# Score banks as two pairs and one exponential over both: regrouping PSUM in the first attention stage

## The chip, the cores and the metric

One NeuronCore of one Trainium2 chip. The metric is the device time of one execution in microseconds (us), the median of three runs of the kernel before. The profile is that of one of the three.

## The reference

The program computes two layers. In each, a convolution or attention block is followed by a mixture of experts. The change touches the attention of the first layer alone, which is, for each of 8 images with 128 channels and 1024 positions, and for 8 heads of 16 channels:

```python
weight = jnp.einsum('bct,bcs->bts', q, k)
weight = jax.nn.softmax(weight.astype(jnp.float32), axis=-1)
a = jnp.einsum('bts,bcs->bct', weight, v).reshape(b, c, t)
out = jnp.einsum('oc,bct->bot', proj_w, xf + a) + proj_b[None, :, None]
```

Then each token is routed to the best two of 8 experts, in the same stage of the kernel. Layer 1 follows: linear attention over 5x5 convolved q, k and v, a second mixture of experts, and residual sums.

## The kernel before, in words

The program is a row of stages with a barrier behind each. The change is in `attend_and_route_first`, which runs from about 149 us to about 1115 us of the span. It has no scheduler: each engine has its own hand-written list of instructions, and semaphores with constant values tie the lists together. PSUM is one tensor `bank` of 8 banks of 512 fp32 each.

**Steps.** An image is worked through in 32 steps (`e`, `STEPS`). A step takes one chunk of 128 keys, one half of the queries (512) and four of the eight heads. TensorE computes their scores in two score pairs. Score pair `x = 2e + pair` is two matmuls (`u` = 0 and 1, one head each, L663), which stand in different rows of the array and write one bank each. ScalarE takes the exponential of each bank (L741) into `P`, which has 4 slots for score pairs. At the end of step `e` TensorE multiplies the probabilities of step `e-1` with the values and adds them up in bank 4 (`weigh`, L645, four matmuls). Every eighth step an accumulated quarter is done: ScalarE copies it out (L720), VectorE moves its row sums (L893), ScalarE takes their reciprocal as a logarithm and an exponential (L726, L728), and GpSimd divides (L1016).

**Units.** The softmax needs each row's maximum ahead of the scores that use it, so TensorE computes coarse scores of the next image and of later heads of this one (`take_max`, L561), and VectorE reduces each bank of 512 to one maximum (`reduce`, L796). There are 128 such units an image. They are issued in pairs, two units that stand in different rows of the array, and the wait for free banks stands ahead of the first of a pair. Eight more units an image do the projection of the image before (`proj`, 2), its transposes (`turn`, 2), its router logits, the ranks of its tokens, and the transposes of the negated maxima (`rows`, 2). `STEP_OF` spreads the 72 groups (64 pairs and 8 single units) evenly over 32 steps: steps 0, 4, 8, 12, 16, 20 and 24 have three pairs each, step 28 two pairs and a `rows` unit, most others two pairs. In the text "step e=4" is the fifth step of an image; the images are 0 to 7.

**Order on TensorE in a step** (`body`, L647 to L680): score pair 0; the first group of units; score pair 1; the rest of the groups; `weigh` of the step before. So in a step of two pairs: scores, pair, scores, pair, weigh. In a step of three pairs: scores, pair, scores, pair, pair, weigh. TensorE's list is strictly in this order, so a wait in it holds all that stands behind.

**Banks before.** Scores rotate through three banks (0, 1, 2), one score matmul at a time. A score pair needs the exponentials up to the first half of the score pair ahead of it. Units rotate through four banks (3, 5, 6, 7). A unit pair with numbers i and i+1 needs the units up to i-3 reduced.

**The first pass.** Ahead of image 0's steps, `first` runs 40 unit pairs with nothing else on TensorE. **The tail.** In the last image there are no units of a next image, so that from step 14 on TensorE has scores and `weigh` alone (and the ranks once, in step 22). **The routing chains.** On VectorE the routing of the image before runs as small operations, each of which waits for the last: `weigh_experts` behind step 16's reduces, `choose_best` behind step 17's, `choose_second` behind step 19's.

## Time and profile before

| what | us |
|---|---|
| median of the three runs | 2307.84 |
| the three runs | 2303.77, 2307.84, 2324.61 |
| the profiled execution: own time | 2324.61 |
| the profiled execution: span | 2322.8 |
| attention stage within the span, about | 149 to 1115 |
| TensorE busy, whole span | 1881.9 |
| VectorE busy | 1420.2 |
| ScalarE busy | 1140.8 |
| exponentials L741, 1024 of them | 555.1 |
| reduces L796, 1024 of them | 638.9 |

The span runs from the first to the last instruction; the own time has 1.8 us more around it. The profiled execution is the longest of the three. TensorE's granted clock is either 1.0 (2.4 GHz) or 0.5 (1.2 GHz) at any moment; a figure between is a mean over a stretch. "Busy" of a matmul is modelled and contains overlap, so that the starts of instructions are better to reckon with than their lengths.

### The profile page before, as it was taken

Reading aid. Unit: us, or ns where it says so; the run is one execution under the profiler, and the core shown is the slowest. Engines: PE = TensorE matmul, PEld = TensorE weight load, DVE = VectorE, ACT = ScalarE, POOL = GpSimd, SP = SyncE. Lnnn points to the kernel's source line nnn. Section 1 sums busy time; section 2 is a strip of 40 time slices with the busy share of each in tenths; the row PEclk is TensorE's granted clock in tenths of the full one; section 3 lists DMA queues with packets and bytes.
Section 4 is the critical chain, followed back from the end, with each engine's and each line's share of the span. In section 5 each row is a group of like instructions: output and inputs, shape, how many; then the busy total and the mean of one; then the engine's idle time right before and its main releaser. Section 6 shows DMA issues by size and latency. Waiting matters only on the chain. (4 is left out here: it accounts for less than half of the span.)

```text
span 2322.8 us, 41479 instructions
## 1 busy us (share of the span) xinstructions
PE 1881.9 (81%) x13306; PEld 1076.1 (46%) x13307; DVE 1420.2 (61%) x3146; ACT 1140.8 (49%) x2178; POOL 728.7 (31%) x845
## 2 busy tenths in 40 slices
PE   5858888888888888888769997897649994599994
PEld 2422222223232323221348776555436662499993
DVE  4767788887878788760326665771434665244454
ACT  4612766776667666565224443442115543244443
POOL 1120003333333415143325555000000667355551
PEclk9965998999899989685779999999979886699996
DMA  4944222313231323010233333421200142233326
GB/s 161 278 175 73 28 47 29 65 29 65 29 65 29 65 29 65 1 37 27 81 96 100 99 100 87 146 99 50 56 20 28 61 134 81 66 94 91 87 77 226
DMA packets 126338, 184.36 MB, mean 79 GB/s; under 512 B 43312, under 2 KB 87600, under 8 KB 123888
## 3 DMA queue, kind: packets, MB, share of 16 engines
q1 hardware_dynamic: 107760, 142.57, 24.3%
q0 software_dynamic: 18432, 39.88, 5.1%
q8 instruction: 87, 1.43, 0.3%
q14 instruction: 59, 0.48, 0.1%
HBM read 99.04 MB, written 73.20 MB: 74 GB/s over the span
## 5 line engine op out<-in xcount | busy, mean ns | idle before, releaser
L741 ACT ACTIVATE P<-bank 128x512 f32<-128x512 f32 x1024 | 555.1, 594 | 333.3 <-PE bank L663 312.4
L796 DVE TENSOR_REDUCE mx<-bank 128x1 f32<-128x512 f32 x1024 | 638.9, 685 | 104.7 <-PE bank L561 100.4
L663 PE MATMUL bank<-qs,ks 50*128 50x512 f32 x1024 | 284.6, 553 | 126.5 <-ACT P L741 126.5
L1307 POOL DMA_INDIRECT results<-yo,places x284 | 274.0, 965 | 284.1 <-DVE yo L1297 237.9
L663 PEld LDWEIGHTS bank<-qs,ks 50*128 50x128 f32 x1024 | 105.3, 203 | 491.8 <-ACT P L741 422.2
L645 PE MATMUL bank<-P,vt 128*32 128x512 f32 x2048 | 317.7, 697 | 0.0
L1223 PE MATMUL bank<-xt,up 128*128 128x256 f32 x1136 | 276.8, 387 | 4.0 <-DVE xt L1274 1.4
L561 PE MATMUL bank<-ks,qs 48*128 48x512 f32 x1024 | 241.5, 470 | 33.7 <-DVE mx L796 29.1
L2306 POOL DMA_INDIRECT dispatched<-planes,places x128 | 124.3, 971 | 418.8 <-DVE stats L2150 356.3
L1223 PEld LDWEIGHTS bank<-xt,up 128*128 128x128 f32 x1136 | 208.1, 193 | 32.2 <-issue 5.0
L1254 ACT ACTIVATE hidden<-bank,rec 128x256 f32<-128x256 f32 x284 | 125.4, 473 | 146.5 <-PE bank L1223 146.5
L1016 POOL TENSOR_TENSOR a<-o,den 128x512 f32<-128x512 f32 x32 | 40.7, 1271 | 443.8 <-ACT den L728 443.8
L561 PEld LDWEIGHTS bank<-ks,qs 48*128 48x128 f32 x1024 | 109.4, 211 | 84.8 <-DVE mx L796 82.1
L1292 DVE TENSOR_TENSOR y<-bank,rec 128x256 f32<-128x256 f32 x142 | 60.3, 424 | 131.3 <-PE bank L1232 131.3
L1232 PE MATMUL bank<-planes,hidden 128*128 x1136 | 138.6, 275 | 0.7 <-DVE y L1292 0.7
L1066 POOL DMA_INDIRECT dispatched<-outgoing,places x128 | 123.8, 967 | 45.2 <-issue 40.1
L1232 PEld LDWEIGHTS bank<-planes,hidden 128*128 128x128 f32 x1136 | 132.6, 192 | 1.0 <-issue 0.9
L1259 ACT ACTIVATE gate<-bank,rec 128x256 f32<-128x256 f32 x142 | 67.2, 473 | 109.7 <-PE bank L1223 109.6
L1734 PE MATMUL bank<-planes,bands 32*32 32x248 f32 (+2 forms) x3840 | 85.7, 395 | 43.3 <-issue 28.2
L1755 DVE STREAM_TRANSPOSE planes<-out 128x1024 f32<-128x1024 f32 x24 | 43.6, 1895 | 99.9 <-ACT out L1747 99.9
L1286 DVE SCALAR_TENSOR_TENSOR hidden<-bank,rec,gate 128x256 f32<-128x256 f32 x142 | 68.6, 484 | 41.8 <-ACT gate L1259 30.5
L1206 PE MATMUL bank<-weights,xr 128*128 128x128 f32 x284 | 55.7, 279 | 47.3 <-DMA xr<-dispatched 47.3
(294 smaller groups left out, 2505.2 us busy)
## 6 DMA issues: line engine op xcount, KB each, us to landing
xr<-dispatched SPq DMA_DIRECT2D x142, 130.0 KB
qk_parts<-parts SPq DMA_DIRECT2D x16, 1024.0 KB, 7.2
qs<-qk_parts SPq DMA_DIRECT2D x84, 128.0 KB
ks<-qk_parts SPq DMA_DIRECT2D x84, 128.0 KB
v_turned<-vt SPq DMA_DIRECT2D x8, 1024.0 KB, 4.5
vt<-v_turned SPq DMA_DIRECT2D x8, 1024.0 KB
bands<-results SPq DMA_DIRECT2D x32, 256.0 KB, 4.0
y<-results SPq DMA_DIRECT2D x32, 256.0 KB
```

What stands on the lines that cost most here:

```text
L561: pe.matmul(bank[:, slot, :], qs[par][rows, pair, c * C:(c + 1) * C].bitcast(F32R), ks[par][rows, pair, half * HALF:(half + 1) * HALF].bit ...
L645: ins = pe.matmul(bank[32 * j:32 * j + 32, 4, :], vt[:, par, s, head * VH:(head + 1) * VH], P[:, (2 * e + j // 2) % SLOTS, j % 2 * HALF:(j ...
L663: ins = pe.matmul(bank[:, (b * SCORES + 2 * x + u) % 3, :], ks[par][rows_of, 2 * g + pair, s * C:(s + 1) * C].bitcast(F32R), qs[par][rows_ ...
L741: act.activation(P[:, x % SLOTS, u * HALF:(u + 1) * HALF], bank[:, (b * SCORES + 2 * x + u) % 3, :], ACT.Exp).then_inc(probs_ready, 1)
L796: dve.tensor_reduce(mx[:, row, half:half + 1], bank[:, slot, :], AX.X, ALU.max).then_inc(unit_freed, 1)
L1066: pool.indirect_dma_start(xd_dram, bass.IndirectOffsetOnAxis(places[:, q, k:k + 1], 0), outgoing[:, q, k, :], None).then_inc(sent, 16)
L1223: ins = pe.matmul(bank[:, 2 + f, 0:SLOT], up[:, p, f * C:(f + 1) * C], xt[:, p, :], start=True, stop=True)
L1232: ins = pe.matmul(bank[:, 6 + p, q * C:(q + 1) * C], hidden[:, p, f, q * C:(q + 1) * C], weights(e, W2 + f * C), start=(f == 0), stop=(f = ...
L1254: act.activation(hidden[:, p, f, :], bank[:, 2 + f, 0:SLOT], ACT.Gelu, bias=rec[:, r, f:f + 1]).then_inc(h_ready, 1)
L1307: pool.indirect_dma_start(yd_dram, bass.IndirectOffsetOnAxis(places[:, p, q:q + 1], 0), yo[:, p, q, :], None).then_inc(sent[p], 16)
L1734: ins = pe.matmul(sums[:, :, y0:y1], bands[rows, m * TAPS + dy, :], plane[:, :, y0 + dy - PAD:y1 + dy - PAD], start=(dy == DY_ORDER[0]), s ...
L2306: pool.indirect_dma_start(xd_dram, bass.IndirectOffsetOnAxis(places[:, p, q, k:k + 1], 0), rows[p][:, q, k, :], None).then_inc(sent[p], 16)
```

## The change

1. Scores get four banks (0 to 3) in two fixed couples: the score pair with `pair` = 0 writes banks 0 and 1, that with `pair` = 1 banks 2 and 3. A score pair now needs the exponentials of the score pair two ahead of it, no longer the first half of the one directly ahead.
2. ScalarE takes both banks of a score pair with one exponential of 128x1024 where it took two of 128x512. So 512 exponentials stand where 1024 stood, and the counts on `probs_ready` halve.
3. Units get three banks (5, 6, 7) where they had four. A pair i, i+1 now needs the units up to i-2 reduced; a single unit i needs those up to i-3, where it needed i-4.
4. The router's centring matmul goes to bank 3, where it went to bank 0 (once in the stage).

```diff
 first():
-    needed = index + (1 if kind == "max" else 0) - 3
+    needed = index + (1 if kind == "max" else 0) - 2
     if needed > 0:
         pe.wait_ge(unit_freed, needed)
 weigh():
-    pe.wait_ge(probs_ready, b * SCORES + 4 * e + 4)
+    pe.wait_ge(probs_ready, b * 2 * STEPS + 2 * e + 2)
 body() of TensorE:
-    pe.wait_ge(probs_ready, max(b * SCORES + 2 * x - 1, 0))
+    pe.wait_ge(probs_ready, b * 2 * STEPS + (x - 1 if prev else max(x - 1, 0)))
     for u in range(2):
-        ins = pe.matmul(bank[:, (b * SCORES + 2 * x + u) % 3, :], ...
+        ins = pe.matmul(bank[:, 2 * pair + u, :], ...
     for index, (kind, k) in ...:
-        slot = UNIT_BANKS[index % 4]
+        slot = 5 + index % 3
         if kind != "max":
-            pe.wait_ge(unit_freed, base + max(index - 3, 0))
+            pe.wait_ge(unit_freed, base + max(index - 2, 0))
         elif k % 2 == 0:
-            pe.wait_ge(unit_freed, base + max(index - 2, 0))
+            pe.wait_ge(unit_freed, base + max(index - 1, 0))
 body() of ScalarE:
-    for u in range(2):
-        act.activation(P[:, x % SLOTS, u * HALF:(u + 1) * HALF], bank[:, (b * SCORES + 2 * x + u) % 3, :],
-                       ACT.Exp).then_inc(probs_ready, 1)
+    act.activation(P[:, x % SLOTS, :], bank[:, 2 * pair:2 * pair + 2, :]
+                   .rearrange("p a t -> p (a t)"), ACT.Exp).then_inc(probs_ready, 1)
```

No matmul and no reduce is added, removed or put elsewhere in its engine's list. Only ScalarE's list changes in its rows. At the beginning of the stage (image 0) it reads before, with the copy of an accumulated quarter (`o`) and the reciprocal of its sums (`den`) between the exponentials (`P`):

```order
L741 ACTIVATE P<-bank 128x512 x36
L720 ACTIVATE o<-bank 128x512
L741 ACTIVATE P<-bank 128x512 x8
L726 ACTIVATE den<-den 128x512
L728 ACTIVATE den<-den 128x512
L741 ACTIVATE P<-bank 128x512 x24
```

and the same place now:

```order
L738 ACTIVATE P<-bank 128x1024 x18
L718 ACTIVATE o<-bank 128x512
L738 ACTIVATE P<-bank 128x1024 x4
L724 ACTIVATE den<-den 128x512
L726 ACTIVATE den<-den 128x512
L738 ACTIVATE P<-bank 128x1024 x12
```

Each two rows of 512 have become one of 1024, and what stands between them is where it was.

## Rows read from the trace of the kernel before

**Rows 1.** The page's groups: the reduces: busy, mean ns, idle before and what ended it.

```profile
L796 DVE TENSOR_REDUCE mx<-bank 128x1 f32<-128x512 f32 x1024 | 638.9, 685 | 104.7 <-PE bank L561 100.4
```

**Rows 2.** Timeline, a step of two pairs: start, length, engine, idle before and releaser.

```profile
641.76 0.50 PE L663 MATMUL bank<-qs,ks 50*128 50x512 f32 x2
642.10 0.39 PE L561 MATMUL bank<-ks,qs 48*128 48x512 f32 x2
...
642.53 2.55 DVE L796 TENSOR_REDUCE mx<-bank 128x1 f32<-128x512 f32 x4 [0.36 <-PE bank L561]
643.01 0.51 PE L663 MATMUL bank<-qs,ks 50*128 50x512 f32 x2 [0.52 <-ACT P L741]
...
643.69 1.06 PE L645 MATMUL bank<-P,vt 128*32 128x512 f32 x8
644.68 0.50 PE L663 MATMUL bank<-qs,ks 50*128 50x512 f32 x2
```

**Rows 3.** Timeline, ScalarE in the same step.

```profile
642.37 2.28 ACT L741 ACTIVATE P<-bank 128x512 f32<-128x512 f32 x4 [0.63 <-PE bank L663]
```

**Rows 4.** Timeline, a step of three pairs (step e=4 of image 4).

```profile
657.70 0.50 PE L663 MATMUL bank<-qs,ks 50*128 50x512 f32 x2
...
659.82 0.19 PEld L561 LDWEIGHTS bank<-ks,qs 48*128 48x128 f32 x2 [0.57 <-DVE mx L796]
660.25 0.16 PEld L645 LDWEIGHTS bank<-P,vt 128*32 128x32 f32 x8 [0.24 <-ACT P L741]
...
661.25 0.50 PE L663 MATMUL bank<-qs,ks 50*128 50x512 f32 x2
```

**Rows 5.** Timeline, a unit pair that waited for a reduce, and the reduce behind it.

```profile
645.13 0.51 PE L561 MATMUL bank<-ks,qs 48*128 48x512 f32 x2
...
645.67 3.08 DVE L796 TENSOR_REDUCE mx<-bank 128x1 f32<-128x512 f32 x5 [0.59 <-PE bank L561]
```

**Rows 6.** Timeline, VectorE alone, steps 16 to 20 of image 4: reduces.

```profile
703.74 1.28 DVE L796 TENSOR_REDUCE mx<-bank 128x1 f32<-128x512 f32 x2
...
705.95 2.48 DVE L796 TENSOR_REDUCE mx<-bank 128x1 f32<-128x512 f32 x4
...
710.43 4.85 DVE L796 TENSOR_REDUCE mx<-bank 128x1 f32<-128x512 f32 x8
...
716.73 3.63 DVE L796 TENSOR_REDUCE mx<-bank 128x1 f32<-128x512 f32 x6
```

**Rows 7.** Timeline, TensorE alone: scores behind the reciprocals, and in step 6.

```profile
656.03 0.51 PE L663 MATMUL bank<-qs,ks 50*128 50x512 f32 x2 [0.95 <-ACT P L741]
...
665.41 0.49 PE L663 MATMUL bank<-qs,ks 50*128 50x512 f32 x2 [0.52 <-ACT P L741]
```

**Rows 8.** Timeline, three pairs of the first pass.

```profile
160.41 3.06 DVE L796 TENSOR_REDUCE mx<-bank 128x1 f32<-128x512 f32 x5
...
161.74 0.79 PE L561 MATMUL bank<-ks,qs 48*128 48x512 f32 x2 [0.40 <-DVE mx L796]
```

**Rows 9.** Timeline, a step of the tail (image 7).

```profile
1060.57 0.79 PE L663 MATMUL bank<-qs,ks 50*128 50x512 f32 x2
...
1062.12 0.79 PE L663 MATMUL bank<-qs,ks 50*128 50x512 f32 x2 [0.75 <-ACT P L741]
...
1064.70 0.80 PE L663 MATMUL bank<-qs,ks 50*128 50x512 f32 x2
```

**Rows 10.** Windows, images 2 and 6: length, busy of five engines, clock, DMA.

```profile
423.50:532.20 108.70, 90.08 (x561) 30.86 (x561) 91.67 (x179) 76.33 (x145) 37.95 (x53) 0.98 0.28 50
...
867.00:988.00 121.00, 104.83 (x561) 34.39 (x561) 92.31 (x179) 76.51 (x144) 37.75 (x53) 0.83 0.15 32
```

**Rows 11.** Windows: the first pass, and the tail.

```profile
149.00:189.00 40.00, 25.77 (x68) 9.63 (x68) 39.36 (x66) 0.00 (x0) 6.75 (x2) 0.50 0.09 27
...
1044.00:1112.00 68.00, 55.74 (x209) 13.33 (x205) 3.19 (x13) 39.45 (x74) 26.73 (x39) 0.50 0.12 36
```

**Rows 12.** The nearest row to the new exponential: another stage, PSUM to SBUF.

```profile
L1747 ACT ACTIVATE out<-bank 128x1024 f32<-128x1024 f32 x24 | 24.3, 1023 | 107.8 <-PE bank L1734 78.3 <-DVE planes L1755 29.6
```

More of the change, by code:

```diff
@@ L423, in attend_and_route_first @@
     CHOICE, RANK = 14, 10
-    UNIT_BANKS = (3, 5, 6, 7)
-    SCORES = 4 * STEPS
     def chunk(b, q):
@@ L602, in first @@
             def first():
-                pe.matmul(bank[:, 0, 0:E], w["centre"], w["moe0_router"], start=True, stop=True).then_inc(centred_router, 1)
+                pe.matmul(bank[:, 3, 0:E], w["centre"], w["moe0_router"], start=True, stop=True).then_inc(centred_router, 1)
                 for index, (kind, k) in enumerate(FIRST_UNITS):
                     if kind != "max" or k % 2 == 0:
-                        needed = index + (1 if kind == "max" else 0) - 3
+                        needed = index + (1 if kind == "max" else 0) - 2
                         if needed > 0:
@@ L609, in first @@
                     if kind == "max":
-                        take_max(0, 0, k, UNIT_BANKS[index % 4])
+                        take_max(0, 0, k, 5 + index % 3)
                     else:
-                        rows(0, 0, UNIT_BANKS[index % 4])
+                        rows(0, 0, 5 + index % 3)
                 pe.wait_ge(router_ready, 1)
@@ L658, in body @@
                             pe.wait_ge(rows_loaded, (2 * b + g + 1) * SHIFTS)
-                        pe.wait_ge(probs_ready, max(b * SCORES + 2 * x - 1, 0))
+                        pe.wait_ge(probs_ready, b * 2 * STEPS + (x - 1 if prev else max(x - 1, 0)))
                         for u in range(2):
                             rows_of = slice(u * ROWS, u * ROWS + KM)
-                            ins = pe.matmul(bank[:, (b * SCORES + 2 * x + u) % 3, :], ks[par][rows_of, 2 * g + pair, s * C:(s + 1) * C].bitcast(F32R),
+                            ins = pe.matmul(bank[:, 2 * pair + u, :], ks[par][rows_of, 2 * g + pair, s * C:(s + 1) * C].bitcast(F32R),
                                             qs[par][rows_of, 2 * g + pair, n * HALF:(n + 1) * HALF].bitcast(F32R), start=True, stop=True)
@@ L898, in first @@
                 dve.wait_ge(centred_router, 1)
-                dve.tensor_copy(router[:], bank[:, 0, 0:E]).then_inc(router_ready, 1)
+                dve.tensor_copy(router[:], bank[:, 3, 0:E]).then_inc(router_ready, 1)
                 for unit, (kind, k) in enumerate(FIRST_UNITS):
                     if kind == "max":
-                        reduce(k, UNIT_BANKS[unit % 4], unit + 1)
+                        reduce(k, 5 + unit % 3, unit + 1)
                     else:
-                        rows(0, 0, UNIT_BANKS[unit % 4], unit + 1)
+                        rows(0, 0, 5 + unit % 3, unit + 1)
             def body(b, before, par, base, prev, more):
@@ L909, in body @@
                     for index, (kind, k) in units_at(e, units):
-                        slot, filled = UNIT_BANKS[index % 4], base + index + 1
+                        slot, filled = 5 + index % 3, base + index + 1
                         if kind == "max":
```

## The prediction

> **What bounds the kernel now.** I read the windows of the images first, then the page's groups, and then the timeline of single steps, as this stage is one pattern repeated. The windows show that an image takes 108.7 us where the clock is full nearly throughout, and up to 121.0 us where it is not, with the same counts of instructions [rows 10]. In the 108.7 us VectorE is busy 91.67, TensorE 90.08 by modelled lengths, ScalarE 76.33. So none is at its end, and the steps must be set by waits between engines. The reader should see in the timeline which waits they are.
>
> A step of two pairs goes round in 2.92 us (641.76 to 644.68) [rows 2]. From its start: scores at 641.76; ScalarE begins on them at 642.37 (0.61) [rows 3]; the second score pair starts at 643.01, 0.64 later, and had waited 0.52 us for ScalarE, since its first bank is one of three and the exponential in the way takes a quarter of 2.28 = 0.57 us; then comes a unit pair and `weigh` at 643.69 (0.68), and the next scores 0.99 behind it. The sum is 0.61 + 0.64 + 0.68 + 0.99 = 2.92. VectorE is not in this chain: its four reduces take 2.55 us, and it idles 0.36 us [rows 2].
>
> Two other waits appear. In a step of three pairs (657.70 to 661.25, 3.55 us) the third pair's weights waited 0.57 us for a reduce [rows 4]. In steps 16 to 20 VectorE runs without a gap, reduces and routing chains in turn [rows 6], and sets the pace.
>
> **The change, part by part.**
>
> *Scores in two couples of banks.* The 0.52 us wait goes. TensorE's own work in a step of two pairs is then scores 0.34 (641.76 to 642.10), and about as much for each of the second scores and the two unit pairs, and 0.99 for `weigh`: 4 x 0.34 + 0.99 = 2.35 us. That would be the pace if nothing were late next. Something is.
>
> *Units in three banks.* The second unit pair of a step now needs the first reduce of the first pair, where it needed only reduces of the step before. Let that reduce start at time 0. It takes 0.68 us (mean 0.685) [rows 1], and 0.05 us later TensorE's weights start. I take 0.73 for both. A pair that waited is followed by `weigh` 0.43 us later (659.82 to 660.25) [rows 4], against 0.34 without the wait. Then 0.99 to the next scores, 0.34 to the next unit pair, and 0.43 from there to its first reduce (642.10 to 642.53) [rows 2]. The sum is 0.73 + 0.43 + 0.99 + 0.34 + 0.43 = 2.92 us. **The new chain is as long as the old one.** VectorE's own 2.55 us don't reach it. I cost a step of two pairs at 0. What is hidden is the freed wait; it would show only if the banks were free sooner.
>
> In a step of three pairs the wait comes twice. From the weights of the second pair to its first reduce are 0.54 us (645.13 to 645.67) [rows 5], and then 0.73 again, so 1.27 more: 2.92 + 1.27 = 4.19 us against 3.55 [rows 4], +0.64. Steps 0, 4, 8, 12 and 24 are such: 5 x 0.64 = +3.2 us an image. Step 28, with `rows` in it, waits for both reduces of its pair where it needed one less: +0.2.
>
> Steps 16 to 20 begin and end with reduces. Before, there are 13.0 us from 703.74 to 716.73 [rows 6], in which VectorE has no gap. The gaps between rows 6's reduces are the chains: 705.95 - 705.02 = 0.93 us behind step 16, 710.43 - 708.43 = 2.0 us behind step 17 (with the row sums L893), 716.73 - 715.28 = 1.45 us behind step 19. Now VectorE can't run the eight reduces of steps 18 and 19 in one row (4.85 us): step 18 takes the new chain's 2.92, and step 19 has 1.27 to its second pair and 1.28 for that, together 5.47, +0.6. Steps 16 and 17 have the same gaps ahead of their last pairs, most of which their chains hid: +0.3 for both. Step 20 then has three pairs and none of them in hand, +0.8. I take +1.7 for the five steps. A row sum's shuffle (0.6 us) behind steps 1 and 25 now delays the next reduce by 0.2 each: +0.4.
>
> What an image gets back: the reciprocals behind steps 2 and 26 held the second scores 0.95 us instead of 0.52 [rows 7], now ScalarE's slack holds them: 2 x 0.43 = -0.9. Where no unit pair follows the freed wait, it is gained: step 6 (665.41, 0.52 [rows 7], now behind it a projection) -0.55, and by the same wait step 13 -0.5, step 22 -0.4, step 10 -0.2, small ones -0.2. Together -2.75.
>
> An image at full clock: 3.2 + 0.2 + 1.7 + 0.4 - 2.75 = +2.75 us. Six whole images (1 to 6): +16.5. Image 0 has no routing and begins at half clock: I take +2. Image 7 up to step 13: +1.
>
> *The first pass.* It runs at half clock [rows 11], and VectorE is its bound: 5 reduces in 3.06 us, so one in 0.60 [rows 8]. The pair at 161.74 waited for the third reduce ahead, and takes 0.79 us and 0.04 to the reduce it feeds. Now it waits for the second ahead. From that reduce's end to its own reduce are 0.05 + 0.79 + 0.04 = 0.88 us, but VectorE has only one reduce left, with 0.52 us to run. So 0.36 us of gap in each of 40 pairs: +14.5 us. At full clock it would be 0.59 against 0.52: +3 us. I take 14.5, as the clock is 0.50 in the row.
>
> *The tail.* Steps 14 to 31 of image 7 have no unit pairs, so nothing takes the freed wait's place. They run at half clock [rows 11] and take 4.13 us (1060.57 to 1064.70), of which the second scores waited 0.75 us [rows 9]. Without it, and with its weights loaded ahead: 0.6 + 0.6 + 1.9 = 3.1 us. With step 13, 19 x 1.03 = -19.5 us.
>
> *The wide exponential.* No row shows it in this stage. From above it is bounded by two of the old ones without overlap, 2 x 0.57 to 2 x 0.6 = 1.2 us, from below by half of four, 1.0. The nearest row, another 128x1024 out of PSUM, has 1.02 [rows 12]. I take that. A step has 2.04 us of it, 2.4 at the upper bound, under 2.9 and 3.1 alike: cost 0 at either bound, hidden behind TensorE. If that cover went (a tail at full clock), it would be the bound. The moved centring matmul: 0, it runs once.
>
> *The clock.* The same instructions took 108.7 us at a mean granted clock of 0.98 and 121.0 at 0.83 [rows 10]: the clock is what tells images apart. The change makes TensorE's idle stretches longer in steps of three pairs (2.69 us of work, 5 x 0.34 + 0.99, in 4.19 us instead of 3.55) and behind the chains of steps 17 and 19. The bounds: nothing more, or every image like image 6. The six images took 678 us together; six of 121.0 are 726, +48. I take a tenth of that for each of two images more, +9.5, nearer to the lower bound because 18 of the 32 steps keep their length and their work.
>
> **Sum.** 16.5 + 2 + 1 + 14.5 - 19.5 + 9.5 = +24 us. Against the profiled execution's 2324.6 us that is 2348.6. That one was the longest of three, 16.8 over the median, and I carry the difference to the median: 2307.8 + 24 = 2332 us.
>
> **The rivals.**
>
> *The clock falls more often.* The same waits, but most images run like image 6. For it: TensorE's share of work in a step of three pairs falls from 0.76 to 0.64. Against it: steps of two pairs keep theirs. Price: the sum without the clock's term is +14.5, and with 48 it is +62.5, 2370 us. The Trainium skill, TensorE: Matmul & The Clock Gate, section on the second failure mode of the clock gate (psum-queue depth-cycling), says that a TensorE which idles in short bits while it cycles through banks swings between its two clocks. By that rule this rival would be the outcome. The trace agrees in so far as image 6 is at 0.83 and image 2 at 0.98 with the same instructions [rows 10].
>
> *The tail goes back to full clock.* TensorE then has no idle time in the tail at half clock, where it idled 0.75 of 4.13 us [rows 9]. At 2.4 GHz a tail step would be ScalarE's 2.04 to 2.1, so 19 x 2.0 = -38.5 in place of -19.5, and with no other clock loss the sum is -4.5: 2303 us, no change. Against it: TensorE was busy 55.74 of the tail's 68 us, 0.82, and the clock stayed at 0.50 all the while [rows 11].
>
> *Faster: three banks are enough.* The freed wait is gained in full. It is decided in one place: whether the second unit pair's weights, asked for 0.34 us behind the second scores, find their bank free. If reduces run early enough, a step of two pairs falls to VectorE's 2.55 us, and nothing is lost in those of three. 18 such steps x 0.37 = -6.7 an image, with the -2.75 about -9.4; x 7 = -66, and the tail's -19.5: 2222 us. For it: VectorE idles 104.7 us in front of reduces, 100.4 of them for TensorE [rows 1]. Against it: the pair behind three banks can't start before 0.73 us into the first reduce, and that is 0.5 us later than TensorE gets there.
>
> *Nothing is changed that counts.* All small terms cancel (first pass at full clock, tail as forecast): within 1%, some 2312 us.
>
> **How the numbers follow.** The forecast has 0.42; its own range is 2315 to 2350, and a little over half of it lies above 2331, where 1% more than before begins (1% is about what a measurement of this kernel can tell from no change). The clock rival has 0.22, the tail at full clock 0.18, faster 0.08, nothing 0.10. Slower by over 1%: 0.22 + 0.25 = 0.47. Faster by over 1%: 0.08, and 0.06 of the tail's. Same: the rest, 0.39. The range leaves out the faster rival and the far end of the clock's: 2293 to 2372 us.
>
> **What would show it.** Right: in the first pass at half clock a pair takes 1.56 us where it took 1.20; steps of two pairs stay at 2.9 us, but the wait has moved from the second scores to the second unit pair, with a reduce as its releaser; steps of three pairs take 4.2; tail steps take 3.1; ScalarE's 512 exponentials take 1.02 each. Wrong: steps of two pairs at 2.6 or below (then three banks are enough), steps of three pairs still at 3.55, or a granted clock per image far from 0.92, either way, which would outweigh the rest.

## The result, and the profile after

The median of the changed kernel is 2387.26 us (2371.07 to 2409.18, four runs), that of the kernel before beside it 2305.81 us. The ratio is 1.0328 [1.0242, 1.0416]: slower, by 81.5 us, and outside the range. A ratio leaves out runs in a slow state, which here means over 1.5% above the fastest run of the same kernel, as the one of 2409.18 us is.

The profiled execution took 2361.93 us, with a span of 2360.0 us, against a span of 2322.8 before: +37.2 us. The rest of the 81.5 lies in which executions were profiled: before's was 18.8 us over its median, and this one is 25.3 us under its own. The other runs of the changed kernel had a lower mean granted clock (2371.07 us at 0.869, 2383.03 at 0.862, 2391.48 at 0.857, 2409.18 at 0.854, against 0.874 in the profiled one).

The page's groups of the changed kernel (busy, mean ns, idle before, and what ended it):

```profile
L793 DVE TENSOR_REDUCE mx<-bank 128x1 f32<-128x512 f32 x1024 | 658.5, 687 | 153.1 <-PE bank L559 149.7
L738 ACT ACTIVATE P<-bank 128x1024 f32<-128x1024 f32 x512 | 497.6, 1022 | 390.5 <-PE bank L661 389.6
L559 PE MATMUL bank<-ks,qs 48*128 48x512 f32 x1024 | 269.5, 523 | 188.0 <-DVE mx L793 187.9
L661 PE MATMUL bank<-qs,ks 50*128 50x512 f32 x1024 | 261.4, 509 | 4.9 <-ACT P L738 4.9
```

The scores (L661) wait for ScalarE 4.9 us in all; the units (L559) wait 188.0 us for reduces. The wait has moved from one engine to the other, and VectorE's idle time grew from 104.7 us [rows 1] to 153.1. The exponential of 1024 takes 1022 ns, as the other stage's does [rows 12].

The timeline of TensorE in the changed kernel, image 4: a step of two pairs, then one of three (start, length, and the idle time before with what ended it):

```profile
700.54 0.50 PE L661 MATMUL bank<-qs,ks 50*128 50x512 f32 x2
700.88 0.40 PE L559 MATMUL bank<-ks,qs 48*128 48x512 f32 x2
701.11 0.39 PE L661 MATMUL bank<-qs,ks 50*128 50x512 f32 x2
702.21 0.50 PE L559 MATMUL bank<-ks,qs 48*128 48x512 f32 x2 [0.71 <-DVE mx L793]
702.65 1.06 PE L643 MATMUL bank<-P,vt 128*32 128x512 f32 x8
703.64 0.49 PE L661 MATMUL bank<-qs,ks 50*128 50x512 f32 x2
...
706.59 0.50 PE L661 MATMUL bank<-qs,ks 50*128 50x512 f32 x2
706.92 0.40 PE L559 MATMUL bank<-ks,qs 48*128 48x512 f32 x2
707.16 0.39 PE L661 MATMUL bank<-qs,ks 50*128 50x512 f32 x2
708.10 0.50 PE L559 MATMUL bank<-ks,qs 48*128 48x512 f32 x2 [0.55 <-DVE mx L793]
709.38 0.70 PE L559 MATMUL bank<-ks,qs 48*128 48x512 f32 x2 [0.78 <-DVE mx L793]
710.02 1.93 PE L643 MATMUL bank<-P,vt 128*32 128x512 f32 x8
711.88 0.79 PE L661 MATMUL bank<-qs,ks 50*128 50x512 f32 x2
```

The second scores start 0.57 us behind the first (700.54 to 701.11) where it was 1.25 (641.76 to 643.01) [rows 2]. The second unit pair then waits 0.71 us for a reduce. In the step of three pairs there are two such waits, 0.55 and 0.78 us, and behind the second something else is seen: `weigh` (four matmuls of the program, eight records) takes 1.93 us where it took 1.06, and scores take 0.79 where they took 0.50. TensorE has fallen to its lower level (1.2 GHz) inside this step. It then takes 5.29 us (706.59 to 711.88), where a step of three pairs at full clock takes 4.2.

The windows of the changed kernel: the first pass, images 1 to 6, and a part of the tail (length, busy of five engines, granted clock, DMA):

```profile
149.00:205.00 56.00, 27.78 (x71) 9.91 (x69) 45.59 (x72) 0.00 (x0) 6.88 (x4) 0.50 0.06 19
320.80:444.10 123.30, 102.39 (x561) 35.95 (x563) 94.27 (x179) 69.61 (x81) 22.22 (x37) 0.85 0.20 35
444.10:567.30 123.20, 101.35 (x561) 35.71 (x561) 94.25 (x179) 69.68 (x80) 37.85 (x53) 0.86 0.24 44
567.30:693.80 126.50, 106.95 (x561) 37.39 (x563) 94.29 (x179) 69.67 (x81) 37.58 (x53) 0.81 0.24 43
693.80:812.50 118.70, 96.84 (x561) 34.41 (x561) 94.21 (x179) 69.48 (x81) 37.70 (x53) 0.90 0.25 46
812.50:935.60 123.10, 101.66 (x561) 35.67 (x561) 94.12 (x179) 69.66 (x80) 37.60 (x53) 0.86 0.25 44
935.60:1054.50 118.90, 95.74 (x561) 33.98 (x563) 94.10 (x179) 69.55 (x81) 37.77 (x53) 0.91 0.16 32
1090.00:1144.00 54.00, 48.48 (x328) 16.04 (x320) 18.25 (x57) 47.80 (x58) 25.85 (x40) 1.00 0.16 49
```

No image runs at 0.98 any more, as image 2 did before [rows 10]; all six lie between 0.81 and 0.91. The tail has gone the other way: 0.50 before [rows 11], 1.00 now.

Where the time went, from the stage's timeline (image by image, from the start of its first scores to that of the next one's):

| part | before | after | difference |
|---|---|---|---|
| start of image 0 (first pass ahead of it) | 197.6 | 212.8 | +15.1 |
| image 0 | 112.2 | 107.4 | -4.8 |
| images 1 to 6 | 677.6 | 733.7 | +56.1 |
| image 7, to its last scores | 124.2 | 89.1 | -35.1 |
| what comes behind | 1211.2 | 1217.0 | +5.9 |
| span | 2322.8 | 2360.0 | +37.2 |

The +56.1 can be split. Take each of the 32 steps at the shortest that it has in any of images 1 to 6, which for nearly all of them is its length at full clock: they add up to 107.7 us before and 111.6 us after. So the waits themselves are 6 x 3.9 = 23 us, and 33 us are the lower clock. Step 19 before and steps 20 and 21 after never run wholly at full clock, so the split is an estimate; with the 0.5 us that step 21 is longer put to the clock, it is 20 and 36 us. The clock's own records say the same: in images 1 to 6 TensorE spent 99 us at 1.2 GHz before and 198 us after.

The last row has a cause of its own. The last division, on GpSimd, starts 7.3 us behind the last scores' start before and 13.9 us behind it after, because the shorter tail leaves GpSimd with more of its list of dispatches (L1063) to work off. Its timeline, first before (last scores at 1111.7), then after (at 1143.0):

```profile
1119.02 1.26 POOL L1016 TENSOR_TENSOR a<-o,den 128x512 f32<-128x512 f32 x1 [3.35 <-ACT den L728]
...
1155.90 0.96 POOL L1063 DMA_INDIRECT dispatched<-outgoing,places  x1 [0.30 <-issue]
1156.88 1.27 POOL L1013 TENSOR_TENSOR a<-o,den 128x512 f32<-128x512 f32 x1
```

### The profile page after: what moved, and what is told of

It is laid out like the page before. It is cut to its first block and busy times, and to the rows that moved or that the text cites. A ratio compares the mean times of both kernels' runs of the same rounds, so it can differ in the third digit from the quotient of the medians.

```text
span 2360.0 us, 40967 instructions
## 1 busy us (share of the span) xinstructions
PE 1877.7 (80%) x13306; PEld 1093.6 (46%) x13307; DVE 1441.9 (61%) x3146; ACT 1084.6 (46%) x1666; POOL 728.8 (31%) x845
## 5 line engine op out<-in xcount | busy, mean ns | idle before, releaser
L793 DVE TENSOR_REDUCE mx<-bank 128x1 f32<-128x512 f32 x1024 | 658.5, 687 | 153.1 <-PE bank L559 149.7
L738 ACT ACTIVATE P<-bank 128x1024 f32<-128x1024 f32 x512 | 497.6, 1022 | 390.5 <-PE bank L661 389.6
L559 PE MATMUL bank<-ks,qs 48*128 48x512 f32 x1024 | 269.5, 523 | 188.0 <-DVE mx L793 187.9
L661 PE MATMUL bank<-qs,ks 50*128 50x512 f32 x1024 | 261.4, 509 | 4.9 <-ACT P L738 4.9
L559 PEld LDWEIGHTS bank<-ks,qs 48*128 48x128 f32 x1024 | 111.7, 215 | 321.3 <-DVE mx L793 321.3
L661 PEld LDWEIGHTS bank<-qs,ks 50*128 50x128 f32 x1024 | 108.8, 210 | 283.6 <-issue 144.3
L1063 POOL DMA_INDIRECT dispatched<-outgoing,places x128 | 123.8, 967 | 45.2 <-issue 41.0
L1731 PE MATMUL bank<-planes,bands 32*32 32x240 f32 (+2 forms) x3840 | 85.9, 395 | 41.9 <-issue 25.4
```

Source lines behind the costliest of these rows:

```text
L559: pe.matmul(bank[:, slot, :], qs[par][rows, pair, c * C:(c + 1) * C].bitcast(F32R), ks[par][rows, pair, half * HALF:(half + 1) * HALF].bit ...
L661: ins = pe.matmul(bank[:, 2 * pair + u, :], ks[par][rows_of, 2 * g + pair, s * C:(s + 1) * C].bitcast(F32R), qs[par][rows_of, 2 * g + pair ...
L738: act.activation(P[:, x % SLOTS, :], bank[:, 2 * pair:2 * pair + 2, :] .rearrange("p a t -> p (a t)"), ACT.Exp).then_inc(probs_ready, 1)
L793: dve.tensor_reduce(mx[:, row, half:half + 1], bank[:, slot, :], AX.X, ALU.max).then_inc(unit_freed, 1)
L1063: pool.indirect_dma_start(xd_dram, bass.IndirectOffsetOnAxis(places[:, q, k:k + 1], 0), outgoing[:, q, k, :], None).then_inc(sent, 16)
L1731: ins = pe.matmul(sums[:, :, y0:y1], bands[rows, m * TAPS + dy, :], plane[:, :, y0 + dy - PAD:y1 + dy - PAD], start=(dy == DY_ORDER[0]), s ...
```

## The experiments

**Units alone, and the exponentials' width.** The first kernel is the one before with three unit banks, scores and exponentials as they were:

```diff
-    UNIT_BANKS = (3, 5, 6, 7)
+    UNIT_BANKS = (5, 6, 7)
-    slot = UNIT_BANKS[index % 4]
+    slot = UNIT_BANKS[index % 3]
-                pe.wait_ge(unit_freed, base + max(index - 2, 0))
+                pe.wait_ge(unit_freed, base + max(index - 1, 0))
```

> The kernel before, with the units alone moved from four banks to three; scores keep their three banks and the exponentials their 512. Theory (three unit banks cost idle TensorE time in steps of three pairs, and the clock falls for it): first pass 1.56 us a pair instead of 1.20 (+15 us), steps of three pairs about 4.2 us instead of 3.55, steps of two pairs still 2.9, the tail still 4.1 if at half clock, none of the new kernel's gains; 2380 to 2420 us. Rival (the units are harmless, the score couples or the wide exponential cost): 2306 us within 1%.

The second is the changed kernel with two exponentials of 512 where it has one of 1024 (its banks kept, and its waits on `probs_ready` with all counts doubled):

```diff
-    act.activation(P[:, x % SLOTS, :], bank[:, 2 * pair:2 * pair + 2, :]..., ACT.Exp)
+    for u in range(2):
+        act.activation(P[:, x % SLOTS, u * HALF:(u + 1) * HALF], bank[:, 2 * pair + u, :], ACT.Exp)
```

> The new kernel with its exponentials cut back to two of 128x512 for each score pair; banks as in the new kernel. Theory: ScalarE is hidden in either form, 2.3 against 2.04 us in steps of 2.9 or more, so the time is that of the new kernel, 2387 us within 1%, except that tail steps at full clock take about 2.3 us instead of 2.0 (up to +6 us). Rival (the wide exponential holds two banks until its end and costs): 20 us or more below the new kernel.

Units alone: 2430.54 us, ratio 1.0614 [1.0508, 1.0719]. The narrow form: 2406.55 us, ratio 1.0507 [1.0425, 1.059]. TensorE's timeline with three unit banks alone, a step of three pairs:

```profile
645.92 0.50 PE L663 MATMUL bank<-qs,ks 50*128 50x512 f32 x2
...
647.17 0.50 PE L663 MATMUL bank<-qs,ks 50*128 50x512 f32 x2 [0.51 <-ACT P L741]
...
648.71 0.51 PE L561 MATMUL bank<-ks,qs 48*128 48x512 f32 x2 [0.78 <-DVE mx L796]
...
650.14 0.50 PE L663 MATMUL bank<-qs,ks 50*128 50x512 f32 x2
```

It takes 4.22 us with both waits in it, the old one for ScalarE (0.51) and the new one for the reduce (0.78). So three unit banks set this step's length. The time is 10 us above the expected range of 2380 to 2420. It is above that of the whole change too: the three unit banks are the loss, and the other half of the change gives some of it back, 43 us by the medians (2430.54 to 2387.26). In the profiled executions 39 us of the difference are in image 7, most of them in the tail, where this kernel's steps take 2.7 us up to step 17 and 4.1 us at half clock behind it, and the changed kernel's 1.8 to 2.3 us.

The narrow form fell within the 1% that was expected. The width hides in the steps of the images: at full clock they are as long with narrow exponentials (the shortest steps add up to 112.0 us, against 111.6). Yet the narrow kernel is 19 us longer by the medians, and its ratio, 1.0507 against 1.0328, is higher. In its profiled execution images 1 to 6 spent 304 us at 1.2 GHz, where the changed kernel's spent 198. So in time the wide exponential may be worth something after all, by way of the clock; how it would do that is not shown.

**The first pass back in four banks.** The changed kernel, with the first pass alone (and the centring matmul, in bank 0) as before:

```diff
-    needed = index + (1 if kind == "max" else 0) - 2
+    needed = index + (1 if kind == "max" else 0) - 3
-    take_max(0, 0, k, 5 + index % 3)
+    take_max(0, 0, k, (3, 5, 6, 7)[index % 4])
```

> The new kernel with the units of the first pass alone back in four banks (3, 5, 6, 7), where no scores are computed yet; the router's centring in bank 0 as before. Theory: a pair of the first pass takes 1.20 us again instead of 1.56, the step stage is unchanged: 15 us less than the new kernel, 2372 us within the clock's noise. Rival (first pass hidden or bound by something else): as the new kernel, 2387.

2372.02 us, ratio 1.0382 [1.0317, 1.0447]; image 0 begins at 195.3 us instead of 212.8. By the medians that is the 15 us expected, but the ratio to the kernel before is no lower than the changed kernel's 1.0328. In the profiled execution image 0 then took 123.5 us where it had taken 107.4, with 69 us of it at 1.2 GHz against 22, so that the gain was gone again. The first pass is worth 15 us at most; the larger loss is elsewhere.

**Is it the clock? TensorE's idle time filled.** To keep every wait and change only what TensorE does in it, a tile of zeros is multiplied into the sums of bank 4, which are open at those places, and so changes no result:

```diff
+    nothing = sb("nothing", [C, 32], F32)
+    def fill(times):
+        for _ in range(times):
+            for j in range(4):
+                pe.matmul(bank[32 * j:32 * j + 32, 4, 0:256], nothing[:], w.all[:, 0:256], start=False, stop=False)
 body(), ahead of a unit pair:
+    if pair and kind == "max" and k % 2 == 0 and e % 8 != 1 and (prev or e) and (len(now) > 4 or e == 18):
+        fill({18: 4, 20: 3}.get(e, 1) if prev and index == now[first_half(now)][0] else 1)
```

This stands in the steps of three pairs, in step 28, and, with four fillings each, in steps 18 and 20.

> The new kernel with idle TensorE time filled: ahead of the unit pairs that wait in steps of three pairs, and ahead of step 18's second pair, TensorE multiplies a zero tile and adds it to the open sums in bank 4 (256 columns, about 0.43 us a filling; 4 in step 18, 3 in step 20). It changes no result. Theory (idle stretches let the clock fall): steps of three pairs stay near 4.2 us and no longer 5.3 to 6.2, half-clock time in images 1 to 6 falls to less than half, 2340 to 2365 us. Rival (the clock's falls have another cause): as many half-clock stretches as in the new kernel, 2387 us or more.

2298.78 us (2293.72 to 2309.08, ten runs), ratio to the kernel before 1.0045 [1.0019, 1.0071]. That is 88 us less than the changed kernel by the medians, 2.8% by the ratios, and 56 us in the profiled executions (2305.47 against 2361.93), and more than was expected of it, with 84 needless matmuls added in each image (168 records: 729 where there were 561). TensorE in the same step 4 of image 4, with its filling (L618):

```profile
673.47 0.49 PE L668 MATMUL bank<-qs,ks 50*128 50x512 f32 x2
...
674.37 0.64 PE L618 MATMUL bank<-weights,nothing 128*32 128x256 f32 x8
674.99 0.50 PE L560 MATMUL bank<-ks,qs 48*128 48x512 f32 x2
675.42 0.64 PE L618 MATMUL bank<-weights,nothing 128*32 128x256 f32 x8
676.27 0.49 PE L560 MATMUL bank<-ks,qs 48*128 48x512 f32 x2 [0.21 <-DVE mx L802]
676.69 1.06 PE L650 MATMUL bank<-P,vt 128*32 128x512 f32 x8
677.69 0.49 PE L668 MATMUL bank<-qs,ks 50*128 50x512 f32 x2
```

and the windows of images 2 and 6:

```profile
435.30:548.00 112.70, 100.20 (x729) 36.22 (x731) 94.06 (x179) 69.42 (x81) 37.89 (x53) 0.98 0.28 48
...
886.00:998.60 112.60, 100.07 (x729) 36.10 (x731) 94.06 (x179) 69.38 (x80) 37.76 (x53) 0.98 0.17 34
```

The step is 4.22 us long (673.47 to 677.69), as without the filling at full clock, and the reduces still end the waits. But every image is now at 0.97 or 0.98 and takes 112.6 to 113.8 us; the six together take 677.1 us, where they took 733.7, and spend 24 us at 1.2 GHz where they spent 198. The waits are all there, and what the clock cost on top is gone.

That the six images now take what they took in the kernel before (677.6) doesn't mean that the waits are free: the kernel before had 99 us at 1.2 GHz of its own. What is left at the lower clock here lies in steps 11 and 12 of each image. The fall in step 11 stands behind no wait and no filling, but behind the router's logits, which TensorE runs there (L629). In image 2, where `weigh` takes 1.93 us again:

```profile
475.47 1.95 PE L629 MATMUL bank<-router,X 128*128 128x8 f32 x16
...
478.34 1.93 PE L650 MATMUL bank<-P,vt 128*32 128x512 f32 x8
```

The filling in steps of three pairs only, steps 18 and 20 left alone:

```diff
-    ... and (len(now) > 4 or e == 18):
-        fill({18: 4, 20: 3}.get(e, 1) if prev and index == now[first_half(now)][0] else 1)
+    ... and len(now) > 4 and e not in (18, 20):
+        fill(1)
```

> The new kernel with fillings only in steps of three pairs other than 20 (and in step 28), none in steps 18 and 20. Theory (both kinds of idle stretch let the clock fall): half of what all fillings brought, steps 0, 4, 8, 12, 16 and 24 stay at 4.2 to 4.5, while steps 18 to 22 run partly at half clock as in the new kernel; 2320 to 2350 us. Rival A (only the routing chains matter): 2380 us. Rival B (only steps of three pairs matter): 2300 us.

And all places as first, but with 16 columns for 256 in each filling matmul:

```diff
-    pe.matmul(bank[32 * j:32 * j + 32, 4, 0:256], nothing[:], w.all[:, 0:256], ...)
+    pe.matmul(bank[32 * j:32 * j + 32, 4, 0:16], nothing[:], w.all[:, 0:16], ...)
```

> The new kernel with the fillings of e3_filler at the same places and in the same number, but of 16 columns each instead of 256, so that nearly nothing is streamed. It changes no result. Theory (it is TensorE's streaming that holds the clock up): the clock falls as in the new kernel, 2370 to 2400 us. Rival (any instruction, or the moved waits, holds it up): near 2299 us as with 256 columns.

Pairs only: 2334.79 us, ratio 1.0149 [1.0073, 1.0225], as expected. Steps 0, 4 and 8 keep 4.2 to 4.5 us, and the clock falls in steps 18 to 22, as it did in the kernel before. So, by the medians, the two kinds of idle time count for 52 and 36 us of the 88. Thin filling: 2345.49 us, ratio 1.0173 [1.0088, 1.0258]. A thin one is 0.26 us of TensorE instead of 0.64:

```profile
705.19 0.26 PE L618 MATMUL bank<-weights,nothing 128*32 128x16 f32 x8
```

It recovers 42 of the 88 us by the medians, and 14 of the 56 in the profiled executions, where images 1 to 6 still spend 157 us at 1.2 GHz. The two expectations had it at either end and not in between.

**The same on the side of the kernel before.** Filled in steps 18 to 20 and in the tail:

```diff
+    if pair and not more and e > 12 and e % 8 != 1:
+        fill(1)
+    if prev and kind == "max" and k % 2 == 0 and (e, pair) in ((18, 1), (19, 0), (19, 1), (20, 1)):
+        fill({(19, 0): 2}.get((e, pair), 1))
```

> The kernel before with fillings (a zero tile times 256 columns added to bank 4) in four waits of steps 18 to 20, and ahead of the second scores in each step of the tail. It changes no result. Theory (idle stretches let the clock fall in the old kernel too): images 1 to 6 take about 108.5 us each instead of 108.7 to 121.0 (-25 us), and the tail runs at full clock at 2.6 us a step instead of 4.1 (-29 us); 2255 to 2275 us. Rival (the old kernel's stretches at half clock have another cause): as before, 2305 us or more.

2270.96 us (2265.25 to 2295.55, five runs), ratio 0.9873 [0.9795, 0.995], within what was expected. Its windows, the tail and image 2:

```profile
1044.00:1082.00 38.00, 33.39 (x277) 9.51 (x279) 1.52 (x7) 32.10 (x61) 15.94 (x26) 1.00 0.07 22
400.00:508.80 108.80, 92.08 (x609) 31.32 (x607) 91.69 (x180) 76.31 (x144) 37.95 (x53) 1.00 0.27 49
```

Images 2 to 5 take 108.7 to 109.0 us, and a tail step 2.7 us at full clock. In the profiled execution image 0 ran at the lower clock for 88 us from its start and took 127.4 us, so even this kernel has such time left.

The two filled kernels give the fairest comparison of the change itself, as both have nearly all of images 1 to 6 at full clock (24 and 20 us at 1.2 GHz). The change still loses: 2298.78 against 2270.96 us, or ratios of 1.0045 against 0.9873, whose intervals lie apart. Images 1 to 6 take 677.1 us against 660.3, so their waits cost 16.8 us by this measure, where the shortest steps gave 20 to 23; the fillings of the kernel before lengthen its images by up to 0.8 us each, so that 16.8 is rather too little.

**A shorter chain by splitting `weigh`.** The kernel before, where `weigh` comes in two halves of 256 columns, one behind each score pair, so that no unit pair stands behind all of it:

```diff
-    def weigh(b, par, e):
+    def weigh(b, par, e, part):
+        first, end = (0, HALF) if s == 0 else (part * HALF // 2, (part + 1) * HALF // 2)
-        ins = pe.matmul(bank[32 * j:32 * j + 32, 4, :], ...
+        ins = pe.matmul(bank[32 * j:32 * j + 32, 4, first:end], ...
```

> The kernel before, banks and exponentials unchanged, with weigh cut in two halves of 256 columns: the first half behind the first score pair and its units, the second at the step's end (only the first of each eight is left whole). Theory (the chain scores, exponential, second scores, weigh sets a step of two pairs): half of weigh moves under the wait for the exponential, 0.61 + 0.64 + 0.68 + 0.5 = 2.45, and VectorE's 2.55 us become the bound; tail steps 3.1 to 3.3 us at half clock; 18 x 0.37 x 7 and 20 more: 2240 to 2260 us. Rival (another wait stands close behind the chain): 2300 us.

The changed kernel with the same edit:

> The new kernel with weigh cut in two in the same way. Theory (the chain first reduce, second unit pair, weigh, next scores sets its steps): half of weigh moves under the wait for the reduce, so the second pair asks for its bank as it comes free, and weigh's second half is 0.5 shorter; steps of two pairs 2.45 to 2.55 us, of three pairs about 3.7 instead of 4.2, and TensorE idles less, so that the clock falls less often; 2220 to 2280 us. Rival (three banks stay the bound in themselves): steps of two pairs at 2.9, 2370 us or more.

Before, split: 2309.3 us, ratio 1.0036 [0.9985, 1.0086]. After, split: 2415.47 us, the median of 2372.09, 2411.34, 2419.6 and 2441.32. Both expectations missed, and by the same thing. The steps do fall, to 2.5 us for two pairs and 3.1 for three in the first kernel, 2.6 and 3.8 in the second, and images 2, 3 and 6 of the first take 106.6 to 106.9 us. But the clock is low for longer: images 1 to 6 spend 246 us at 1.2 GHz in the first (99 without the split), and 491 us in the second (198). Windows of images 2 and 4 of the kernel before, split:

```profile
419.10:525.70 106.60, 99.65 (x783) 37.40 (x781) 91.07 (x179) 76.27 (x145) 37.94 (x53) 0.90 0.29 51
632.30:752.20 119.90, 113.47 (x783) 41.33 (x783) 91.56 (x180) 76.42 (x144) 37.61 (x53) 0.77 0.25 46
```

Two more tell how much of that is idle time. The split kernel before, with the filling in steps 0, 11 and 18 to 20:

```diff
+    if (prev or e) and kind == "max" and k % 2 == 0 and (e, pair) in {(18, 1): 1, (19, 0): 2, (19, 1): 1, (20, 1): 1, (11, 1): 1, (0, 0): 1}:
+        fill(...)
```

> The kernel with weigh cut in two (e4_split_before) plus fillings ahead of unit pairs in steps 0, 11, 18, 19 and 20. It changes no result. Theory (weigh in halves does shorten the steps to 2.5 us, and only the clock took that back): with the idle stretches filled the images stay at full clock, 95 to 105 us each, and the time falls to 2230 to 2260 us. Rival (short matmuls of 256 columns leave the clock low in themselves, filled or not): half-clock stretches stay as long as in e4_split_before, 2290 us or more.

and the same without steps 0 and 11:

> As e10_split_fill, without the fillings in steps 0 and 11, so that they stand in steps 18, 19 and 20 alone. It changes no result. Theory (a filling in step 11, where TensorE has no idle time, lengthens that step and helps no clock, as e11 and e12 showed): step 11 takes 3.6 to 5.1 us instead of 4.3 to 6.8, 5 to 10 us less: 2249 to 2256 us. Rival (those two fillings did keep the clock up): 2265 to 2290 us.

2259.35 us, ratio 0.9771 [0.9685, 0.9856], just within what was expected, and 2258.59 us, ratio 0.9838 [0.9784, 0.9891], between its two expectations; one run of the latter took 5137 us and stands apart. Images 1 to 6 spend 85 and 68 us at 1.2 GHz, where the split alone left 246. Image 2 of the first of them:

```profile
403.00:505.20 102.20, 96.85 (x851) 37.23 (x852) 90.67 (x180) 76.21 (x144) 37.94 (x53) 1.00 0.30 53
```

These are the shortest kernels of the study, some 2% under the kernel before and 5% under the changed one, and the fillings in steps 0 and 11 bring nothing that shows. Last, the changed kernel with both edits, halves of `weigh` and the first filling:

> The new kernel with weigh in halves (e5_split_after) and with the fillings of e3_filler. It changes no result. Theory A (the low clock of e5 is entered through the same idle stretches): filled, the images run at full clock at 2.6 us a step of two pairs, 100 to 106 us each, 2240 to 2270 us. Theory B (halves of 256 columns keep the clock low in themselves): images of 125 to 140 us as in e5, 2370 us or more.

2343.57 us, ratio 1.016 [1.0047, 1.0272], between the two theories: 72 us under the median of the split changed kernel and 29 under its fastest run, and 45 us above the filled one with `weigh` whole. Its steps of three pairs grew from 3.8 to 4.6 us, and steps 11 and 12 still run at the lower clock in most images, up to step 15 in some, and parts of steps 17 and 18.

**Filling the first pass.** Both filled kernels were also given fillings in the second half of the first pass, and in step 11; the changed one had its four banks there again.

```diff
+    if kind == "max" and k % 2 == 0 and index > 40:
+        for j in range(4):
+            pe.matmul(bank[32 * j:32 * j + 32, 4, 0:256], nothing[:], w.all[:, 0:256], start=True, stop=True)
```

> The new kernel with fillings in its steps of three pairs, in step 11 and behind the chains, the first pass in four banks, and fillings in the second half of the first pass. It changes no result. Theory: the fillings' gain (about 88 us) and the first pass's 15 us add up, and image 0 starts at full clock (another 5 to 10 us): 2270 to 2290 us. Rival (they are the same time counted twice): 2299 us as with the fillings alone.

> The kernel before with the fillings of e8_filler_before, one more in step 11, and fillings in the second half of the first pass, so that image 0 begins at full clock. It changes no result. Theory: image 0 takes 102 to 108 us instead of 112 to 127 (5 to 15 us), step 11's falls go: 2250 to 2265 us. Rival (the first pass keeps the clock low whatever is filled in): 2271 us as with e8_filler_before.

2303.42 us, ratio 0.9991 [0.9953, 1.0028], and 2306.14 us, ratio 0.9988 [0.9942, 1.0035]: both theories missed, and only the rival of the first, 2299 us, came near. The window of the first pass of the second:

```profile
149.00:200.00 51.00, 40.90 (x188) 13.06 (x187) 43.53 (x72) 0.00 (x0) 7.44 (x4) 0.50 0.07 21
```

The clock stayed at 0.50, so the fillings only stood in the way: image 0 began at 209.5 us in the first kernel (195.3 with four banks and no filling) and at 208.5 in the second (197.6 before), and step 11, 4.0 us before, took 4.7 to 6.6 us. These two do not make up the whole 35 us between the second kernel and the filled kernel before; the rest stays open.

## Why the prediction was wrong

**The step that failed is the clock's term**, "a tenth of that for each of two images more, +9.5, nearer to the lower bound because 18 of the 32 steps keep their length and their work". In the profiled execution it was 33 us over images 1 to 6 (36 with step 21's share put to it, 39 if the waits are taken from the two filled kernels), and the runs around the median have a lower clock still. The reason given was of the wrong kind. It set shares of work in whole steps beside each other (0.76 to 0.64 in a step of three pairs, unchanged in one of two), but a fall of the clock is set off at one place, and its cost is paid in every step until the clock is back: step 4 above falls behind its second wait, and the next scores still run at half clock. In the kernel before, falls began at steps 11 or 18 to 20 alone; in the changed one they begin also at steps 0, 4, 12, 16 and 24, which are steps of three pairs that the change had made 0.67 to 0.70 us longer. The filled kernel shows that the clock's fall is the cost and no mere companion of the waits, as it keeps the waits and returns the time. The prediction's own sign of being wrong, a granted clock per image far from 0.92, came: 0.81 to 0.91.

**Term by term, in the profiled executions:**

| term | forecast | measured |
|---|---|---|
| waits, images 1 to 6 | +16.5 | +23 (17 to 23) |
| the clock, images 1 to 6 | +9.5 | +33 (33 to 39) |
| image 0 | +2 | -4.8 |
| first pass | +14.5 | +15.1 |
| image 7 with the tail | +1 - 19.5 | -35.1 |
| behind the last scores | not in the sum | +5.9 |
| sum | +24 | +37.2 |

The clock's term was 23 us too small, and the tail's gain 17 us too small. These two errors work against each other, and that is luck: without it the profiled execution would not have come within 14 us of the 2348.6 forecast for it.

- Steps of two pairs, 2.92 us with the wait moved to the second unit pair: held (2.9; 188.0 us of waits for reduces, 4.9 for exponentials).
- Steps of three pairs, 4.19 us: held (4.2), and the experiment with units alone puts it on the three banks.
- An image at full clock, +2.75 us: +3.9 by the shortest steps, +2.8 by the two filled kernels. Step 28 went from 3.3 to 3.5 us as said, step 6 from 5.5 to 4.7 and step 22 from 2.9 to 2.4, a little more than said. The gain behind the reciprocals (0.40 for 0.43) and the loss behind the row sums (0.18 for 0.2) held.
- First pass, +14.5 us: +15.1. A pair takes 1.57 us where 1.56 was forecast.

The timeline of the changed kernel's first pass, whose reduces now come in twos with 0.28 us between:

```profile
160.47 1.29 DVE L793 TENSOR_REDUCE mx<-bank 128x1 f32<-128x512 f32 x2 [0.28 <-PE bank L559]
161.22 0.80 PE L559 MATMUL bank<-ks,qs 48*128 48x512 f32 x2 [0.78 <-DVE mx L793]
162.05 1.29 DVE L793 TENSOR_REDUCE mx<-bank 128x1 f32<-128x512 f32 x2 [0.28 <-PE bank L559]
162.79 0.80 PE L559 MATMUL bank<-ks,qs 48*128 48x512 f32 x2 [0.78 <-DVE mx L793]
```

- The wide exponential, 1.02 us and cost 0: 1.022, and a step's length at full clock does not depend on it. That the narrow kernel spends more time at the lower clock was in no term.
- The tail, -19.5 us with a step of 3.1 at half clock: it ran at full clock, 1.8 and 2.2 us a step in turn, and steps 14 to 31 took 36.9 us where they had taken 71.7. Here the second rival had the outcome. Its mechanism, a tail that goes back to full clock, could not show in this execution, as the clock had not fallen ahead of the tail. It did show in the kernel with fillings in pairs only: there the clock fell just ahead of image 7's step 12, and from step 15 on the tail ran at 1.00. With three score banks (units alone) the tail began at full clock, fell in step 18 and stayed at 0.50. The timeline of TensorE in two steps of the changed kernel's tail, one of 2.35 us, in which the second scores waited 0.41 us for ScalarE, and one of 1.83:

```profile
1107.75 0.50 PE L661 MATMUL bank<-qs,ks 50*128 50x512 f32 x2
...
1108.67 0.50 PE L661 MATMUL bank<-qs,ks 50*128 50x512 f32 x2 [0.41 <-ACT P L738]
1109.10 1.07 PE L643 MATMUL bank<-P,vt 128*32 128x512 f32 x8
...
1110.10 0.91 PE L661 MATMUL bank<-qs,ks 50*128 50x512 f32 x4
...
1111.93 0.49 PE L661 MATMUL bank<-qs,ks 50*128 50x512 f32 x2
```

- Image 0, +2 us: -4.8. It reached full clock after two steps, where it had taken nine.
- Carrying the difference to the median: the sum was made against the profiled execution, and both kernels' executions differ by their clock. That one was 18.8 us over the median, the changed kernel's 25.3 under; 44 us of the 81.5 come by that door. Why the changed kernel's other runs had the clock low for longer is not in any trace, as one execution was profiled.

**Which rival.** The first rival, the clock that falls more often, named the mechanism and came 17 us short of the median (2370 for 2387). Its price was near for two reasons that offset each other in part: in the profiled execution the clock took 33 to 39 of its 48 us, and the runs around the median lost more. The Trainium skill, TensorE: Matmul & The Clock Gate, section on the second failure mode (psum-queue depth-cycling), tells of a kernel in which short idle bits between groups of matmuls, bank by bank, make the clock go back and forth; the trace agrees, with images at 0.81 to 0.91 that a filling brought to 0.97 and 0.98. I gave it 0.22 where the clock of the kernel before fell in every one of images 1 to 6, for 99 us in all; it deserved to be the forecast. The faster rival is ruled out by the steps of two pairs, which stayed at 2.9 us.

**What stays open.** Why halves of `weigh` bring long stretches at the lower clock although TensorE is busy 113.47 of 119.9 us there: fillings in steps 18 to 20 took much of it away in the kernel before, and fillings left 102 us of 491 in the changed one. Why the clock falls in step 11, behind the router's logits and no wait. And why a filling of 16 columns recovers a part of what one of 256 does, at the same places and between the same waits, though it leaves most of the idle time: idle time alone is thus not shown to be what sets a fall off. Filling only part of a wait, in several sizes at one place, was not tried.

## What to carry to other kernels

Where a change gives one engine's bank to another, write down which wait takes the freed one's place and how long the buffer's owner runs between its uses; here that gave the lengths of steps of two and three pairs to 0.1 us. Then look at where TensorE's idle time falls, not at its share: if the traced kernel already has the same work at two granted clocks, a new wait inside a busy step can cost more at the lower clock than by its length (33 us to 23 here), and the price at the upper bound is a better start than a tenth of it. To find out whether a loss is the waits' or the clock's, fill the wait with matmuls on zeros and keep everything else.

## What the runs showed of the hardware

- Needless matmuls made the changed kernel 88 us faster by the medians (2387.26 to 2298.78 us; ratios 1.0328 and 1.0045), with steps of two and three pairs as long as before at full clock, and the kernel before 31.8 us faster than its own median of 2302.71 (ratio 0.9873 [0.9795, 0.995]).
- The same images cost more at the lower clock: images 1 to 6 of the changed kernel took 733.7 us with 198 us at 1.2 GHz, and 677.1 with 24.
- Among runs of one kernel the time follows the mean granted clock: 2361.93 us at 0.874, 2391.48 at 0.857.
- The clock fell with TensorE busy 113.47 of 119.9 us (0.77 granted), and stayed at full nearly throughout with 100.20 of 112.70 (0.98): the busy share of a whole image, which is itself higher where matmuls are slower, did not tell which it would have.
- In the first pass, 40.90 us of matmuls in 51.00 us left the clock at 0.50.
